# Graph-attention and attention layer on one core: raw weight rows moved out of the first chunk's sender buffers

### What is the reference?

```python
xn = layernorm(x)                                  # x: (1250, 1024)
h  = rmsnorm(xn) * rms_w @ W_down                  # 256 features, 4 heads of 64
xl, xr = h @ Wl, h @ Wr
e = einsum(leaky_relu(xl[src] + xr[dst]), att)     # one score for each edge and head
out = segment_softmax_sum(e, xl[src], dst) @ W_up  # over the edges of each receiver
Q, K, V = l2norm(xn @ W_q.T), l2norm(xn @ W_k.T), xn @ W_v.T
x = x + out + Q * (sum(K * V, over tokens) / 1250)
x = x + top1_of_2_experts(layernorm(x)) + shared_ffn(layernorm(x))
```

### What does the change do?

Of the fourteen raw-row buffers, eleven are used now, and none of them lies under ring buffer 2 (rows 5, 6 and 7 stay unused). Blocks 0 to 10 of the sixteen have a buffer each; blocks 11 to 15 are loaded into rows 0 to 4 a second time, block i after the transposes of block i - 11. Before, blocks 0 to 13 had a buffer each, and 14 and 15 went into rows 0 and 1 after the transposes there. Chunk 0's gathers wait for no transposes any more, those of chunks 1, 2 and 3 for 9, 14 and 16 (before: 11, 16 and 16). The first scores wait for 7 (before: 12), and the first two loads of W_q for 10 and 11 (before: 13 and 14).

```diff
--- before.py
+++ after.py
@@ -117,7 +117,7 @@
 
         x_all = arena[0:PR, 0:T * D].rearrange("p (t d) -> p t d", t=T)
         wrow = [arena[:, D * i:D * i + D] for i in list(range(T + 2))] + [wraw[:, i, :] for i in range(2)]
-        W_BUFS = [wrow[i] for i in (*range(T + 2), T + 2, T + 3, 0, 1)] + [wrow[T + 2 + r % 2] for r in range(KD)]
+        W_BUFS = [wrow[i] for i in (0, 1, 2, 3, 4, T, T + 1, T - 2, T - 1, T + 2, T + 3, 0, 1, 2, 3, 4)] + [wrow[T + 2 + r % 2] for r in range(KD)]
 
         nrow = first_w(0, N)
         passed_row = first_w(N, 1875)[0:RP].bitcast(bf16).rearrange("p (k n) -> p k n", k=RK)
@@ -350,21 +350,20 @@
                 for cut in CUTS:
                     sp.dma_start(xr_tab[rows, :].rearrange("(t p) w -> p t w", p=PR)[cut], XRs[cut, 2 * b:2 * b + 2, :]).then_inc(xr_stored, 16)
 
+            W_AT = ((0, 1), (2, 3), (4, 5), (6,), (7, 8))
             for b in range(NB):
                 sp.wait_ge(xn_ready, 2 * b + 2)
-                load_w(2 * b)
-                load_w(2 * b + 1)
+                for i in W_AT[b]:
+                    load_w(i)
                 store_rows(b)
                 if b >= 2:
                     store_tables(b - 2)
+            sp.wait_ge(xT_pe, 4 * NB)
+            load_w(9)
             load_w(10)
-            load_w(11)
             store_tables(NB - 2)
-            sp.wait_ge(xT_pe, 4 * NB)
-            load_w(12)
-            load_w(13)
-            for i in range(14, 16):
-                sp.wait_ge(w_pe, i - 13)
+            for i in range(11, 16):
+                sp.wait_ge(w_pe, i - 10)
                 load_w(i)
             sp.wait_ge(xT_stored, 16 * NB)
             sp.wait_ge(xl_stored, 32 * NB)
@@ -391,7 +390,7 @@
             load_xb(0)
             load_xb(1)
             for i in range(2):
-                sp.wait_ge(w_pe, 2 * KD - 3 + i)
+                sp.wait_ge(w_pe, 10 + i)
                 load_w(2 * KD + i)
             for u in range(QC - 2):
                 store_sums(u)
@@ -476,8 +475,8 @@
                 pool.wait_ge(tab_here[q // TABS], 16 * min(TABS, QC - q // TABS * TABS))
                 if q >= RING:
                     pool.wait_ge(sums, q - RING + 1)
-                else:
-                    pool.wait_ge(w_pe, (KD, KD + 3, 2 * KD, 2 * KD)[q])
+                elif q:
+                    pool.wait_ge(w_pe, (9, 14, 16)[q - 1])
                 for j in range(G):
                     g.indirect_dma_start(XL[:, r, j, :], None, xl_tab[:, :],
                                          bass.IndirectOffsetOnAxis(TAB[:, q, j:j + 1], 0)).then_inc(xl_here[r], 16)
@@ -987,7 +986,7 @@
                 TT(x[:, 0:5], x[:, 0:5], x[:, 5:10], ALU.add).then_inc(part_sums, 1)
 
             at.link(v.tensor_copy(att_ps, att8[:, :]))
-            dve.wait_ge(w_pe, KD + 4)
+            dve.wait_ge(w_pe, 7)
             def key_value(n):
                 t, h, bank = n // 4, n % 4 - 2, ps[n % 3][0:PR, :]
                 to = Kt[:, t % 4, 512 * h:512 * h + 512]
```

### Where does the old version spend its time?

How to read it: one execution, slowest core, us unless ns; L and a number is a source line. 1 busy time by engine, 2 the same in 40 slices (tenths; PEclk the granted TensorE clock), 3 DMA queues, 4 the chain that set the end, 5 groups by cost and what they waited for, 6 DMA issues and landing times.

```text
span 1251.2 us, 12534 instructions
## 1 busy us (share of the span) xinstructions
PE 1090.3 (87%) x3366; PEld 603.4 (48%) x3366; DVE 762.1 (61%) x1142; ACT 606.9 (49%) x2165; POOL 577.0 (46%) x579
## 2 busy tenths in 40 slices
PE   6898288999888998978997987859999988999995
PEld 4786144554444444444454543324665545444442
DVE  6641788798888888976887956675544541122111
ACT  1446487897887978777887973111000000111110
POOL 0375777777777777777777700000000022222220
PEclk9899699999999999999899986569999999999998
DMA  9776345544344444447775554503333212322221
GB/s 216 233 239 193 103 146 159 161 116 140 112 123 124 113 126 128 129 122 250 243 234 179 143 170 148 192 31 124 99 103 111 83 33 74 107 83 83 83 84 46
DMA packets 77423, 168.56 MB, mean 135 GB/s; under 512 B 23220, under 2 KB 39804, under 8 KB 77355
## 3 DMA queue, kind: packets, MB, share of 16 engines
q0 software_dynamic: 40448, 87.71, 25.1%
q1 hardware_dynamic: 36349, 79.53, 19.5%
q10 hardware_dynamic: 558, 0.52, 0.1%
HBM read 134.89 MB, written 34.32 MB: 135 GB/s over the span
## 4 chain that ended last, share of the span: by engine, by line
PE 41%; POOL 24%; DVE 14%; issue 12%; DMA 5%; DVEq 2%; ACT 1%; ACTq 0%; POOLq 0%
PE ps L1292 34%; POOL arena L482 21%; DMA XR<-xr_tab,nidx 4%; POOL XR L486 3%; PE ps L1404 3%; DVE arena L969 2%; DVE arena L970 2%; DVE sc L971 2%; DVEq L1061 2%; DVE blk L1112 1%; DVE arena L987 1%; PE ps L1503 1%; DMA arena<-x_d,inv 1%; PE ps L1312 1%; PE ps L1300 1%
## 5 line engine op out<-in xcount | busy, mean ns | idle before, releaser
L482 POOL DMA_INDIRECT arena<-xl_tab,TAB x420 | 406.9, 969 | 140.3 <-issue 123.7
L1404 PE MATMUL ps<-WT,blk 128*125 128x512 f32 x960 | 424.1, 596 | 1.9 <-ACT WT L567 1.2
L637 ACT ACTIVATE arena<-arena,sc 128x64 f32<-128x64 f32 x1680 | 405.5, 333 | 1.4
L1404 PEld LDWEIGHTS ps<-WT,blk 128*125 128x125 f32 x960 | 181.8, 190 | 217.3 <-issue 212.1
L1292 PE MATMUL ps<-WT,blk 128*125 (+3 forms) x632 | 248.8, 549 | 8.3 <-DVE arena L1187 3.3
L1292 PE MATMUL ps<-arena,ident 128*128 128x256 f32 x420 | 122.2, 448 | 75.3 <-DVE arena L987 75.3
L1292 PEld LDWEIGHTS ps<-WT,blk 128*125 128x125 f32 x632 | 115.4, 190 | 128.6 <-issue 121.0
L1292 PEld LDWEIGHTS ps<-arena,ident 128*128 128x128 f32 x420 | 92.8, 225 | 115.2 <-issue 71.9
L969 DVE TENSOR_TENSOR arena<-arena,ps 128x2560 f32<-128x2560 f32 x42 | 118.5, 2821 | 1.4
L970 DVE SCALAR_TENSOR_TENSOR arena<-arena,ps 128x2560 f32<-128x2560 f32 x42 | 118.5, 2821 | 1.4
L971 DVE TENSOR_REDUCE sc<-arena 128x40 f32<-128x2560 f32 x42 | 118.4, 2820 | 1.4
(11 more groups left out here) (284 smaller groups left out, 964.3 us busy)
## 6 DMA issues: line engine op xcount, KB each, us to landing
blk<-xnT_d SPq DMA_DIRECT2D x20, 500.0 KB, 5.0
WT<-in_L_ffn_w_dram SPq DMA_DIRECT2D x4, 2048.0 KB, 16.4
arena<-xl_tab,TAB POOLq DMA_INDIRECT x420, 2.8
o_d<-oo SPq DMA_DIRECT2D x40, 128.0 KB, 1.9
xnT_d<-WT SPq DMA_DIRECT2D x5, 1000.0 KB, 6.2
q_d<-wraw SPq DMA_DIRECT2D x10, 500.0 KB
arena<-q_d SPq DMA_DIRECT2D x10, 500.0 KB
arena<-in_x_dram SPq DMA_DIRECT2D x10, 500.0 KB
```

Of the source, the lines that this page charges most:

```text
L482: g.indirect_dma_start(XL[:, r, j, :], None, xl_tab[:, :], bass.IndirectOffsetOnAxis(TAB[:, q, j:j + 1], 0)).then_inc(xl_here[r], 16)
L637: last = a.mul(m, m, sc[:, r, j, h:h + 1])
L1404: last = mm(ps[n % 3][0:PR, :], XB[i % 2][:, c, :], wt[:, w, c, half], start=c == 0, stop=c == KD - 1)
```

### How long did it take before?

| what | value |
|---|---|
| median of three runs | 1251.76 us (1251.26 to 1255.08) |
| the profiled execution's own time | 1253.3 us |
| its span | 1251.2 us |
| TensorE matmul busy | 1090.3 us, 87% |
| VectorE busy | 762.1 us, 61% |
| ScalarE busy | 606.9 us, 49% |
| GpSimd busy | 577.0 us, 46% |

### What was predicted before the run?

The prediction took GpSimd's gathers to set the pace where the change acts, so an earlier first gather passes through to the end: 1251.8 - 7.5 = 1244.3 us, with a range of 1240.5 to 1250.

### Faster or slower?

Change in run time: -0.71%.

The changed kernel took 1244.33 us (median of five runs, 1240.50 to 1245.29) against 1251.76 us before: a ratio of 0.9929, with a 95% interval of 0.9917 to 0.9941. That is 7.4 us less, 0.7%. The profiled execution, the slowest of the five, took 1245.29 us, with a span of 1243.4 us.

A forecast was written before the change was run, and what follows sets the result against it.

The forecast's parts named there:

- GpSimd sets the pace where the change acts: Gathers, 112.63 to 721.7 us: GpSimd runs them with almost no gap but the issue gap of 0.3 us.
- The first gather moves by 7.5 to 9 us: Chunk 0's first gather: freed from TensorE's transposes, it waits only for the sender table's store and starts 7.5 to 9 us earlier.
- It passes through one for one: From first gather to kernel end: the last chunk's gather, scores and sum are chained, so the earlier start should reach the end.
- The second loads are free: Raw-row loads before the first sums: three more second loads cost about nothing, as TensorE stands idle 24.59 us there anyway.
- The queue may give back a microsecond: Chunk 0's gathers: they now meet the second loads in the queue, which may cost a microsecond of the gain.
- TensorE has about 50 us of waits left behind the first sum, so it can follow GpSimd: TensorE's sums: of 75.3 us total wait, about 50 us of slack lie behind the first, so it can follow.
- The way to the slower side, one more stretch of low TensorE clock: Stages after the gathers: one more slice at clock 0.5 to 0.6 gives about 1257 us; chance of slower 0.06.
- The other way, TensorE sets the pace and the time stays at about 1250 us: Gathers: earlier ones only meet fuller queues, TensorE sets the chunk pace, about 1250 us; chance of within 0.3% 0.14.

### Why was the prediction right, and where its terms were off?

The change lets the first of 462 gathers start about 7 us earlier (6.4 us between the two profiles, 7.25 us measured from the issue of the sender table's store in each), and because GpSimd issues these gathers one behind the other almost without a pause, up to the last chunk, the kernel ends 7.4 us earlier (1251.76 to 1244.33 us). With only that first wait put back, and all the rest of the change left in, the kernel took 1250.84 us, a ratio of 0.9995 (0.9981 to 1.0009) to the kernel before. That wait is the cause.

**GpSimd sets the pace where the change acts: right.** The prediction read this from the gathers' idle time, nearly all of it the gap of 0.30 us between two issues, although TensorE is busy for 88% of the span and its share of the chain of waits is more than twice that of GpSimd (47% to 20% after). In the stretch from 126 to 740 us of the changed kernel GpSimd is even the least busy of the four: 452.6 us, against 546.4 for TensorE, 505.7 for VectorE and 487.2 for ScalarE. From the first to the last gather it took 608.1 us before and 607.8 us after, and between 607.8 and 609.6 us in every kernel that had all gathers. TensorE holds this run up only once, where a gather waits for a ring buffer to be summed: for 2.3 us before and 1.6 us after. With a quarter of the K, V and Q products left out, 99.8 us less work for TensorE, the kernel took 1244.51 us, as long as with them. With 38 of the 462 gathers left out it took 1190.59 us, 53.7 us less. VectorE does not set the pace either: it waits 109.2 us for receiver rows after the change. That the pace is GpSimd's issuing and not the transfers behind it is read from the traces alone: where the gathers of chunk 0 landed 4.2 to 6.7 us after their start instead of 2.7 to 5.2, they were still issued every 1.25 us.

**The first gather moves by 7.5 to 9 us: right, at the lower end.** It was put at 103.5 to 105 us, from the time that the table stores took to land; for the earliest of these, 103.5, the prediction gave no row. In the profile after it started at 106.22 us, 1.2 us behind that range, in an execution whose first stage ran 0.84 us late; measured from the issue of the sender table's store it starts 6.25 us behind it instead of 13.50, a gain of 7.25 us. In two kernels with the same start of the gathers but less work behind it, the first gather started at 104.91 and 104.16 us, 5.85 and 5.00 us behind the issue of the store, a gain of 7.65 and 8.50 us. The store landed 4.3, 4.0 and 3.6 us after the last of its transfers was issued, where the prediction took 4.1. So in single executions both the first stage and the landing of the store scatter by about a microsecond, and that the sum took the lower end, 7.5 us, and the medians differ by 7.4 us is closer than these terms are known.

**It passes through one for one: right.** With the first gather held back to 121.65 us, 15.4 us later than in the changed kernel's profile, the kernel took 1260.16 us, 15.8 us more; against the kernel before, which ran beside it, the first gather was 9.0 us later and the time 9.2 us longer. The part behind the gathers keeps its length within a microsecond or two: from the last gather to the fill that follows the last product it is 35.3 us before and 33.3 us after, and from there to the end of the span 495.2 and 496.1 us. Of these 2.0 us, 1.6 are the last gather's landing, 9.7 and 8.1 us, and no run ties that to the change.

**The second loads are free: right.** The K and V products begin 22.9 us after the issue of the sender table's store, before and after, and behind ScalarE's last copy in both. With the first wait put back and the five second loads left in, the kernel took as long as the kernel before, which has two (a ratio of 0.9995). There is also room behind them: TensorE waits 17.38 us between the first product and the first sum even now.

**The queue may give back a microsecond: the delay came, but it cost nothing.** The ten sender gathers of chunk 0, now beside the second loads of the raw rows, landed 4.2 to 6.7 us after their start instead of 2.7 to 5.2, and VectorE's first scores began 17.2 us behind the first gather instead of 15.4, 1.8 us given back there. But the gathers were issued every 1.25 us as all others, the first sum came 41.1 us behind the first gather in both kernels, and the run of gathers is as long as before.

**TensorE has about 50 us of waits left behind the first sum, so it can follow GpSimd: right, and there is more room than that.** With 38 gathers left out, the kernel was expected to gain at most 48 us, with TensorE as the limit behind that, and gained 53.7. TensorE did not hold it back: its waits for sums fell by 35.1 us (66.2 to 31.1), and its busy time by 20.8 us (1092.8 to 1072.0) for the same matmuls; a matmul of the sums took 401 instead of 451 ns.

**The way to the slower side, one more stretch of low TensorE clock: it did not come.** The granted clock after is 0.5 to 0.6 of full speed in slices 25 to 27 of 40, the same three slices as before.

**The other way, TensorE sets the pace and the time stays at about 1250 us: it did not come.** The time is 1244.33 us, and with a quarter of the K, V and Q products left out it did not move.

### What carries over to other kernels?

Look for the engine whose idle time in a stage is almost nothing but its issue gap: it is the one to suspect as the pace-setter there, even if another engine has the larger busy share and the larger share of the chain of waits. Where it sets the pace and the next stage waits for its last result, as here, a microsecond by which its first instruction starts earlier is a microsecond of the kernel. When a buffer is reused across a stage boundary, place the old contents so that the pace-setting engine's first buffer is free of them, and pay with second loads in a stretch where the reader of those loads has slack. To test a pace-setter, take work from the suspect and from its rival in turn: 99.8 us less on TensorE moved nothing here, 38 gathers less moved 54 us.

### What did the hardware show beside that?

**A gather is held up beside one kind of VectorE instruction.** Undisturbed, a gather occupies GpSimd for 0.946 us. The gathers above 1.0 us, 38 of 462 before, 40 of 462 after and 39 of 424 with one gather in eleven left out, all overlap VectorE's halving add of a chunk's messages, which reads two operands from SBUF. All but one (1.01 us, at 628.27 us in the changed kernel) start while the add runs, and end 0.81 to 0.83 us after it. The order matters: gathers that were already running when the add began, 31 before the change and 33 after it, took at most 0.99 us, and so did the 3 and 2 that began in its first 0.02 us. Both from the timeline, the kernel before first and the changed kernel second:

```profile
152.22 1.49 DVE L987 TENSOR_TENSOR arena<-arena 128x1280 f32<-128x1280 f32 x1
...
152.62 1.91 POOL L486 DMA_INDIRECT XR<-xr_tab,nidx  x1 [0.30 <-issue]
```

```profile
305.67 1.48 DVE L986 TENSOR_TENSOR arena<-arena 128x1280 f32<-128x1280 f32 x1
306.05 1.93 POOL L485 DMA_INDIRECT XR<-xr_tab,nidx  x1 [0.30 <-issue]
...
310.37 2.82 DVE L968 TENSOR_TENSOR arena<-arena,ps 128x2560 f32<-128x2560 f32 x1
...
310.78 0.95 POOL L481 DMA_INDIRECT arena<-xl_tab,TAB  x1 [0.30 <-issue]
```

The add ends at 153.71 us in the first and the gather at 154.53; in the second they end at 307.15 and 307.98. The twice as long add of L968, with one operand in PSUM, lets a gather beside it through in 0.95 us. In sum the stalls come to 30 us before, 31 us after (all gathers' time above 0.946 us each) and 24 us with one gather in eleven left out, which is the 7 us that leaving them out gained beyond the missing gathers' own time. The Trainium skill states, in "SBUF — State Buffer", section "Who interferes with whom", that a VectorE instruction with two SBUF inputs contends with a GpSimd instruction that reads SBUF, and that the order of issue decides which of the two is blocked. By that rule gathers that read their row numbers from SBUF and start second would be held until the add is over, and the trace agrees, with the 0.82 us that they still need behind it. The same section reports a probe in which `tensor_tensor`, the kind of the add, did not hold up DMAs; for these gathers the measured 0.82 us behind the add decide. That these stalls are caused by the add is read from the traces and was not tried by moving the add.

**TensorE's clock follows its work.** Busy times in one stretch of the second stage, 320 to 430 us from the start (columns: stretch and length, then PE, PEld, DVE, ACT and POOL busy with their counts, granted clock, DMA share, GB/s), of the changed kernel, of the one with a quarter of the products left out, and of the one with one gather in eleven left out:

```profile
320.00:430.00 110.00, 99.11 (x251) 52.37 (x252) 91.25 (x109) 87.06 (x345) 84.71 (x84) 0.91 0.42 119
```

```profile
320.00:430.00 110.00, 88.48 (x214) 48.10 (x215) 90.24 (x107) 87.32 (x348) 84.71 (x84) 0.84 0.42 118
```

```profile
320.00:430.00 110.00, 109.24 (x300) 56.09 (x299) 101.91 (x116) 97.06 (x386) 84.17 (x85) 1.00 0.44 126
```

The mean granted clock is 0.91 in the first, 0.84 in the second, where TensorE waits more, and in the third, with 109.24 us busy, it is full, 2.4 GHz throughout; the lower means are stretches at 1.2 GHz mixed in. The sum of a chunk shows both levels in the changed kernel's timeline: its ten matmuls took 4.63 us at 147.34 us, behind a wait of 17.38 us, and 2.32 us at 308.53 us, without one. Not every wait shows so: at 175.93 us, behind 1.42 us, they took 2.40 us. The row without a wait:

```profile
308.53 2.32 PE L1291 MATMUL ps<-arena,ident 128*128 128x256 f32 x10
```

So part of the work taken from TensorE, which does not set the pace here, comes back as slower matmuls that cost nothing: with a quarter of the products left out, a matmul of the sums took 504 ns instead of 451. And its room behind the gathers is larger than its waits say: with 38 gathers left out it was busy 20.8 us less for the same matmuls.

The Trainium skill says in "TensorE: Matmul & The Clock Gate", section "What's actually happening", that the throttled state is the default and activity releases it; the trace agrees, with the 4.63 us behind the wait and the 2.32 us without one.
